# Two mixture-of-experts stages: the down-projection turned round and split like the up-projection, gates applied as broadcast rows

## The diff under test

In both stages the down-projection now holds the weights and moves the hidden tile, so that its result lies with the 128 features on the partitions and 512 rows of x as columns. Both operands are split into f32r halves: for each chunk of a unit GpSimd copies the hidden tile to its high half, VectorE subtracts it to get the low half, and TensorE runs three matmuls of 512 columns, as in the up-projection. The gates are transposed, stored to DRAM, and for each unit a row of 512 gates is loaded back, broadcast to all partitions. VectorE multiplies the result by that row and adds it to an accumulator in the turned layout, in two instructions of 512 columns (for a shared expert one); once a turn TensorE transposes the accumulator back and VectorE adds it into x. The bias b2 is now a column that VectorE adds, not a matmul. Weights arrive raw into buffers for 8 experts (layer 1) or 4 (layer 3); ScalarE makes the high half and GpSimd the low half of both weight matrices, 4 experts ahead of the units and the others between them. The layer 3 weights are no longer loaded after the layer 1 experts but by the queue of the masked attention of layer 3 and by the stage itself, shared experts first. The gates are computed after the first split of x, and the splits of the later turns are made between units. Loops over units are unrolled. Buffers are taken in another order so that all of it fits.

The core of the diff:

```diff
+    k.attention1.close()
+def order_of_experts(shared):
+    return list(range(8, 8 + shared)) + list(range(8))
+def load_expert(k, sp, tag, at):
+    e = order_of_experts(2 if tag == "e3" else 0)[at]
+    for j, source in enumerate(("L3_W1", "L3_W2") if tag == "e3" else ("L1_up_w", "L1_down_w")):
+        sp.dma_start(k.raw[tag][at % len(k.raw[tag])][:, j, :], k.d[source][:, e, :]).then_inc(k.raw_in[tag], 16)
...
     E = RE + shared
-    UPS, DOWNS, XTS = (2, 3, 6), (4, 5), (0, 7)
-    NU, ND = len(UPS), len(DOWNS)
+    UPS, DOWNS, XTS, GATES, BACK = (2, 3, 6, 0), (4, 5), (0, 7), 1, 7
...
+    ORDER = order_of_experts(shared)
+    UNITS = [(i, e) for i in range(TURNS) for e in ORDER]
...
-        x_high, x_low = sb("x_high", [P, TURNS, N], F32R, c=KINDS), sb("x_low", [P, TURNS, N], F32R, c=KINDS)
-        first_high, first_low = sb("first_high", [P, E, 512], F32R), sb("first_low", [P, E, 512], F32R)
-        h = sb("h", [P, 4, N], c=2)
+        x_high, x_low = sb("x_high", [P, 2, N], F32R, c=KINDS), sb("x_low", [P, 2, N], F32R, c=KINDS)
+        raw, raw_in = k.raw[tag], k.raw_in[tag]
+        first_high, second_high, first_low, second_low = (sb(n, [P, E, 512], F32R) for n in ("first_high", "second_high", "first_low", "second_low"))
+        h, h_high, h_low = sb("h", [P, 4, N], c=2), sb("h_high", [P, 4, N], F32R, c=2), sb("h_low", [P, 4, N], F32R, c=2)
...
+            @block.sync
+            def _(sp):
+                for at in range(RAW, min(E, RAW + EARLY)):
+                    sp.wait_ge(w_low, 2 * (at - RAW) + 2)
+                    load_expert(k, sp, tag, at)
+                sp.wait_ge(gT_r, 1)
+                for j in range(TURNS):
+                    sp.dma_start(row_of_gates[:, j * N:(j + 1) * N], gateT[j * GP:(j + 1) * GP, :]).then_inc(stored, 16)
+                sp.wait_ge(stored, 16 * TURNS)
+                for n, (i, e) in enumerate(UNITS):
+                    if n >= 1 and n - 1 + RAW + EARLY < E:
+                        sp.wait_ge(w_low, 2 * (n - 1 + EARLY) + 2)
+                        load_expert(k, sp, tag, n - 1 + RAW + EARLY)
+                    if e >= RE:
+                        continue
+                    m = ROUTED.index(n)
+                    if m >= NG:
+                        sp.wait_ge(done, ROUTED[m - NG] + 1)
+                    sp.dma_start(gate_row[m % NG][:], row_of_gates[e, i * N:(i + 1) * N].partition_broadcast(P)).then_inc(rows_in[m % NG], 16)
+            def lows(pool, at):
+                e = ORDER[at]
+                for j, (high, low) in enumerate(((first_high, first_low), (second_high, second_low))):
+                    pool.wait_ge(w_high, 2 * at + j + 1)
+                    nc.gpsimd.tensor_tensor(low[:, e, :], raw[at % RAW][:, j, :], as_f32(high[:, e, :]), ALU.subtract).then_inc(w_low, 1)
...
-                with pool.Fori(0, E) as e:
-                    pool.wait_ge(w_high, e + 1)
-                    of = lambda x: flat(x[:, bass.ds(e, 1), :])
-                    nc.gpsimd.tensor_tensor(of(first_low), of(first), as_f32(of(first_high)), ALU.subtract).then_inc(w_low, 1)
+                for at in range(EARLY):
+                    lows(pool, at)
+                for n in range(len(UNITS)):
+                    for c in range(4):
+                        pool.wait_ge(act_r, 4 * n + c + 1)
+                        if n >= 2 and c == 0:
+                            pool.wait_ge(dn_ps, n - 1)
+                        nc.gpsimd.tensor_copy(h_high[n % 2][:, c, :], h[n % 2][:, c, :]).then_inc(high_r, 1)
+                    if n + EARLY < E:
+                        lows(pool, n + EARLY)
...
+            def split(v, order, j):
+                tt, ts = nc.vector.tensor_tensor, nc.vector.tensor_scalar
+                v.wait_ge(xT_r, j + 1)
+                if j >= 2:
+                    v.wait_ge(up_ps, 4 * E * (j - 1))
...
+            def low_halves(v, n):
+                for c in range(4):
+                    v.wait_ge(high_r, 4 * n + c + 1)
+                    nc.vector.tensor_tensor(h_low[n % 2][:, c, :], h[n % 2][:, c, :], as_f32(h_high[n % 2][:, c, :]), ALU.subtract).then_inc(low_r, 1)
+            def evict(v, order, n):
+                i, e = UNITS[n]
+                opening = e == ORDER[0]
+                out, mine = k.bank[DOWNS[n % ND]][:], acc[i % 2]
+                v.wait_ge(dn_ps, n + 1)
+                if opening and i >= 2:
+                    v.wait_ge(back_ps, i - 1)
+                offset = w["L3_b2"][:, e:e + 1] if bias else 0.0
+                if e >= RE and opening:
+                    ins = nc.vector.tensor_scalar(mine, out, offset, None, ALU.add)
+                elif e >= RE:
+                    ins = nc.vector.scalar_tensor_tensor(mine, out, offset, mine, ALU.add, ALU.add)
+                else:
+                    m = ROUTED.index(n)
+                    v.wait_ge(rows_in[m % NG], 16 * (m // NG + 1))
+                    order.mark(nc.vector.scalar_tensor_tensor(mine if opening else scaled, out, offset, gate_row[m % NG][:], ALU.add, ALU.mult))
+                    order.settle()
+                    if not opening:
+                        order.mark(nc.vector.tensor_tensor(mine, mine, scaled, ALU.add))
+                        order.settle()
+                    v.sem_inc(done, 1)
+                    ins = None
+                if ins is not None:
+                    order.mark(ins)
+                    order.settle()
+                    v.sem_inc(done, 1)
+                if e == ORDER[-1]:
+                    v.sem_inc(acc_r, 1)
+            def join(v, i):
+                v.wait_ge(back_ps, i + 1)
+                xs = k.x[:, i * T:(i + 1) * T, :]
+                nc.vector.tensor_tensor(xs, xs, k.bank[BACK][:].rearrange("p (t d) -> p t d", t=T), ALU.add).then_inc(joined, 1)
...
+                split(v, order, 0)
+                gates(v, order)
+                for n, (i, e) in enumerate(UNITS):
+                    low_halves(v, n)
+                    if n >= 1:
+                        evict(v, order, n - 1)
+                    if n % E == 1 and i >= 1:
+                        join(v, i - 1)
+                    if n % E == 2 and i + 1 < TURNS:
+                        split(v, order, i + 1)
...
-                gates(v, last_order)
-                last_order.close()
-                with v.Fori(0, TURNS) as i:
-                    nc.vector.tensor_copy(gate_now[:], gate[:, bass.ds(i * T, T), :]).then_inc(now_r, 1)
-                    v.wait_ge(now_r, i + 1)
-                    for e in range(E):
-                        if bias and e == E - 2:
-                            v.wait_ge(gT_ps, i + 1)
-                            nc.vector.tensor_copy(gateT[:], k.bank[1][0:E, 0:N]).then_inc(gT_r, 1)
-                        v.wait_ge(dn_ps, i * E + e + 1)
-                        for t in range(T):
-                            xt = flat(k.x[:, bass.ds(i * T + t, 1), :])
-                            ins = nc.vector.scalar_tensor_tensor(xt, k.bank[DOWNS[e % ND]][:, t * P:(t + 1) * P], gate_now[:, t, e:e + 1], xt, ALU.mult, ALU.add)
-                        ins.then_inc(done, 1)
-                        v.wait_ge(done, i * E + e + 1 + ND)
...
+                def highs(act, at):
+                    e = ORDER[at]
+                    act.wait_ge(raw_in, 32 * (RAW if at < RAW else E if at >= RAW + EARLY else min(E, RAW + EARLY)))
+                    for j, high in enumerate((first_high, second_high)):
+                        nc.scalar.copy(high[:, e, :], raw[at % RAW][:, j, :]).then_inc(w_high, 1)
+                for at in range(EARLY):
+                    highs(act, at)
...
+                for at in range(EARLY, RAW):
+                    highs(act, at)
+                for n, (i, e) in enumerate(UNITS):
+                    if n == 2:
+                        act.wait_ge(gT_ps, 1)
+                        nc.scalar.copy(gateT[:], k.bank[GATES][:]).then_inc(gT_r, 1)
+                    for c in range(4):
+                        act.wait_ge(up_ps, 4 * n + c + 1)
+                        if n >= 2 and c == 0:
+                            act.wait_ge(dn_ps, n - 1)
+                        u = e * 4 + c
+                        nc.scalar.activation(h[n % 2][:, c, :], k.bank[UPS[(4 * n + c) % NU]][:], act_fn, bias=w["L3_b1"][:, u:u + 1] if bias else 0.0).then_inc(act_r, 1)
+                    if n + RAW < E:
+                        highs(act, n + RAW)
...
-            def down(pe, i, e):
-                pe.wait_ge(done, i * E + e + 1)
-                pe.wait_ge(act_r, i * E * 4 + e * 4 + 4)
-                gated = bias and e == E - 1
-                if gated:
-                    pe.wait_ge(gT_r, i + 2)
+            def up(pe, n):
+                i, e = UNITS[n]
+                kind = 0 if e >= RE else KINDS - 1
+                pe.wait_ge(halves, i + 1)
+                pe.wait_ge(w_low, 2 * ORDER.index(e) + 1)
+                for c in range(4):
+                    u = 4 * n + c
```

(117 more changed lines are left out.)

110 lines of the change are left out of this document (53 added, 57 removed).

## The computation

```python
def _L1_ffn_ref(x, router_w, up_w, down_w):      # 8 experts, 4 kept, 128 -> 512 -> 128
    router_logits = jnp.einsum('bsd,de->bse', x, router_w)
    routing_weights = jax.nn.softmax(router_logits, axis=-1)
    topk_weights, topk_indices = jax.lax.top_k(routing_weights, K)
    topk_weights = topk_weights / jnp.sum(topk_weights, axis=-1, keepdims=True)
    h = jnp.einsum('bsd,edh->bseh', x, up_w)
    h = jax.nn.gelu(h)
    expert_outputs = jnp.einsum('bseh,ehd->bsed', h, down_w)
    gathered = jnp.take_along_axis(expert_outputs, topk_indices[:, :, :, None], axis=2)
    return jnp.sum(topk_weights[:, :, :, None] * gathered, axis=2)
...
    # layer 3: 8 routed experts, 2 kept by sigmoid scores, and 2 shared ones, with biases b1, b2
    h_s = _experts_mlp(u, g_shared, W1_s, b1_s, W2_s, b2_s).sum(axis=-2)
...
    return u + h_s + h_r
...
    x = x + _L1_ffn_ref(_layernorm(x, axis=-1), L1_ffn_router_w, L1_ffn_up_w, L1_ffn_down_w)
...
    x = x + _L3_ffn_ref(_layernorm(x, axis=-1), ...)
```

## Where the time went without the edit

| what | before |
|---|---|
| median of three runs | 1517.56 us |
| the profiled execution, its own time | 1518.38 us |
| its span in the trace | 1516.5 us |
| granted TensorE clock over the span | 0.888 of full speed |
| TensorE busy (share of the span) | 1180.2 us (78%) |
| VectorE busy | 790.1 us (52%) |
| ScalarE busy | 611.9 us (40%) |
| GpSimd busy | 352.4 us (23%) |

### One profiled run, no edit

The page is one execution under the profiler, slowest core; times in us unless marked ns, Lnnn a source line. Parts: engine busy times, 40 slices in busy tenths (PEclk is TensorE's granted clock), DMA queues, the critical chain, the costliest instruction groups (busy, mean ns, idle before and its releaser), DMA issues. The chain is left out here.

```text
span 1516.5 us, 24529 instructions
## 1 busy us (share of the span) xinstructions
PE 1180.2 (78%) x8062; PEld 910.5 (60%) x8066; DVE 790.1 (52%) x2640; ACT 611.9 (40%) x1407; POOL 352.4 (23%) x442
## 2 busy tenths in 40 slices
PE   3763489999999599999635858243888669999998
PEld 3551256666666499999632525231444358998997
DVE  3556547777777631111485853595777484112111
ACT  1334545555554244443133533011555633444342
POOL 1210026666667500000150016370000040000000
PEclk9885679999999799999876979655999969999999
DMA  4250000000000000000353200017111000000000
GB/s 137 60 191 0 17 12 1 1 2 2 1 1 2 1 1 1 0 0 0 138 153 134 89 2 0 29 34 224 27 53 48 2 0 1 1 0 0 0 0 28
DMA packets 48669, 52.77 MB, mean 35 GB/s; under 512 B 6532, under 2 KB 43416, under 8 KB 47201
## 3 DMA queue, kind: packets, MB, share of 16 engines
q1 hardware_dynamic: 48592, 51.83, 10.7%
HBM read 37.69 MB, written 14.91 MB: 35 GB/s over the span
## 5 line engine op out<-in xcount | busy, mean ns | idle before, releaser
L1121 DVE SCALAR_TENSOR_TENSOR x_stream<-bank,e_gate_now,x_stream 128x128 f32 x288 | 81.1, 345 | 357.1 <-PE bank L1167 337.8
L1149 ACT ACTIVATE e_h<-bank,w_L_b 128x512 f32<-128x512 f32 x160 | 106.4, 689 | 152.2 <-PE bank L1199 152.2
L1652 ACT ACTIVATE L_prob<-bank 128x512 f32<-128x512 f32 x192 | 112.6, 602 | 116.7 <-PE bank L1692 115.2
L1167 PE MATMUL bank<-w_L_W,e_h 128*128 128x128 f32 x1280 | 155.3, 280 | 4.8 <-DVE x_stream L1121 2.8
L1167 PEld LDWEIGHTS bank<-w_L_W,e_h 128*128 128x128 f32 x1280 | 152.1, 195 | 9.5 <-DVE x_stream L1121 3.2
L1621 DVE TENSOR_REDUCE L_nmax<-bank 128x2 f32<-128x512 f32 x192 | 123.1, 684 | 26.1 <-PE bank L1682 24.8
L1682 PE MATMUL bank<-L_ks,L_qs 128*128 128x256 bf16 x384 | 81.6, 299 | 53.1 <-DMA L_ks<-L_stack 43.7
L1149 ACT ACTIVATE e_h<-bank 128x512 f32<-128x512 f32 x128 | 76.4, 599 | 113.8 <-PE bank L1199 107.7
L1197 PE MATMUL bank<-e_x_high,e_first_high 128*128 x288 | 119.5, 415 | 1.0 <-DVEq L1098 1.0
L1167 PEld LDWEIGHTS bank<-down_w,e_h 128*128 128x128 f32 x1024 | 118.6, 192 | 2.2
L880 ACT ACTIVATE ca_prob<-ca_sm,ca_mx 128x128 f32<-128x128 f32 (+1 forms) x256 | 112.9, 446 | 15.3 <-DVE ca_mx L837 15.3
(11 more groups left out here) (338 smaller groups left out, 2169.9 us busy)
## 6 DMA issues: line engine op xcount, KB each, us to landing
L_stack<-L_parts SPq DMA_DIRECT2D x48, 256.0 KB, 3.0
w_L_W<-in_L_W SPq DMA_DIRECT2D x2, 2560.0 KB, 11.5
L_qs<-L_stack SPq DMA_DIRECT2D x8, 432.0 KB
L_ks<-L_stack SPq DMA_DIRECT2D x8, 432.0 KB
L_qs<-L_stack SPq DMA_DIRECT2D x8, 396.0 KB
L_ks<-L_stack SPq DMA_DIRECT2D x8, 396.0 KB
up_w<-in_L_up_w SPq DMA_DIRECT2D x1, 2048.0 KB, 9.3
down_w<-in_L_down_w SPq DMA_DIRECT2D x1, 2048.0 KB, 13.8
```

The lines of the kernel that those rows point to most:

```text
L1121: ins = nc.vector.scalar_tensor_tensor(xt, k.bank[DOWNS[e % ND]][:, t * P:(t + 1) * P], gate_now[:, t, e:e + 1], xt, ALU.mult, ALU.add)
L1149: nc.scalar.activation(h[e % 2][:, c, :], k.bank[UPS[u % NU]][:], act_fn, bias=w["L3_b1"][:, u:u + 1] if bias else 0.0).then_inc(act_r, 1)
L1167: ins = nc.tensor.matmul(o, h[e % 2][:, c, t * P:(t + 1) * P], second[:, e, c * P:(c + 1) * P], start=(c == 0), stop=(c == 3 and not gated))
L1652: nc.scalar.activation(flat(prob[h % NP][:]), k.bank[BE[h % 2]][:], ACT.Exp, scale=SCALE).then_inc(ex_r, 1)
```

## A guess before measuring

TensorE was taken to bound both expert stages. 75 us off the path, less about 6 us for turns and tails, about 3 for gate rows and a few for raw loads, gave 1453 us, between 1432 and 1500.

## On the chip

Run time went down by 1.8%.

The changed kernel takes 1490.74 us (median of five runs, 1483.18 to 1492.59) against 1517.56 us; the ratio to the kernel before is 0.9822, with a 95% interval of 0.9803 to 0.9841. That is 27 us less, not the 65 us forecast. The time lies inside the stated range of 1432 to 1500 us, near its upper end. The profiled execution, with 1483.18 us, is the shortest of the five: its causal attention began with a granted clock of 0.83 where the profiled execution of before had 0.71, and the stretch up to the layer 1 experts came out 6.9 us shorter, with no changed stage in it.

The account below looks back on a forecast made before the run.

Parts of the forecast that it names:

- the dense stretches: Expert stages of layers 1 and 3: 195 us becomes 170, 264 us becomes 214, together 75 us off the path.
- what comes back: Eight turns' transposes and joins plus longer tails (about 6 us), first gate rows (about 3), raw loads (a few us).
- a few us in all: Expert stages: ten units carry two GpSimd subtractions of 1.27 us while weights are split, making 5.9 us a unit.
- VectorE at about 4.1 us a unit: Expert units: four subtractions and two eviction steps of 0.68 us each on VectorE, under 5.5 us a unit.
- its way to a slower kernel: Expert units: GpSimd's copy or VectorE-GpSimd interference makes chunks 1.7 us, units 6.8, time near 1550 us; slower had chance 0.13.
- The heads were forecast 3 us longer in all: Ahead of the first down-projections: the wait for the first gate rows through DRAM, about 3 us.
- The wait for the first gate row: Expert stages: the first gate rows come through DRAM, adding about 3 us to the path.
- The raw loads ahead of the masked attention: Layer 3's masked attention: raw weight loads ahead of it put a few us back on the path.

## Looking back

### Why the prediction was right in direction and wrong in size

**The main cause of the measured outcome.** TensorE's unit fell, because twelve f32r matmuls of 512 columns (2.72 us) replaced 32 passes in f32 (3.49 us): in layer 3 a unit went from 6.3 to 5.44 us. From the first to the last down-projection the two stages now take 177.0 and 229.7 us instead of 196.5 and 264.9, 54.7 us less. About half of that came back elsewhere: by the traces the heads of the two stages (the work ahead of the first down-projection) became 15 us longer and the Fourier stage with the masked attention 11 us. The forecast put the dense stretches at 75 us less and what comes back at 10 us, and 27 us are left of its 65.

**The forecast of the dense stretches was right in steady state and wrong for the first turn.** It put them at 170 and 214 us. With every step at its steady length they would take 171 and 215 us. But 6 us in layer 1 and 15 us in layer 3 are lost in the first turn, where VectorE and GpSimd also have the weight splits, the split of the next x and, in layer 3, the normalise-and-add block beside the units. The forecast had "a few us in all" for GpSimd's weight splits, and nothing for VectorE's splits of the next x and its normalise-and-add block, which it left out without a reason. Without the normalise-and-add block the layer 3 stage was 8.5 us shorter; with GpSimd's copies left out the two first turns lost 9 us instead of 21; with both left out, and the early weight loads, they lost nothing.

**The step that failed: VectorE at about 4.1 us a unit, with room for everything else.** The forecast took 0.68 us for each of VectorE's six instructions in a unit, four subtractions and two steps of adding the result, and so saw 1.3 us of room under TensorE's 5.4. In the run the subtraction took 0.93 us and VectorE was busy 93.8 of 100 us in steady state. With GpSimd's copies taken out it took 0.70 us, VectorE was busy 74 of 100 us, and the kernel gained 8 us, although TensorE's steady unit stayed the same length. With a third of the down-projection's matmuls left out the kernel gained only 5 us: in the turns without extra work on VectorE a unit did fall to 4.53 us, but in the others VectorE fell behind and TensorE waited. So the steady units still fitted, beside GpSimd's copies, but VectorE had next to no room for the one-off work of the first turns, and that became waits of TensorE. Of the 38 us by which the gain fell short, the first turns are 21, the heads 12 and the attention about 8, as far as stretches of single traces can be added.

The Trainium skill, SBUF — State Buffer, section "Who interferes with whom", states that a VectorE instruction with two SBUF inputs contends with a GpSimd instruction that reads SBUF, and that one with at most one SBUF input, outside the two-port modes, does not. By that rule the subtraction should stretch beside GpSimd's copies, and the step that reads the result from PSUM and multiplies it by the gate row should not; the trace agrees: 0.93 us with GpSimd's copies against 0.70 us without them for the first, and for the second, in layer 1, 0.68 us with them and 0.69 us without. The addition into the accumulator, with both inputs in SBUF, took 0.91 and 0.69 us. The forecast did name VectorE and GpSimd getting into each other's way as its way to a slower kernel, and priced it as a chunk of 1.7 us instead of 0.8; the copy took 0.92 us, and what cost time was VectorE, which the forecast's sum had as free.

**The heads were forecast 3 us longer in all and became 15 us longer.** Before, the first down-projection needed only the gelu. Now its last third needs low halves that VectorE makes after the gates, and the gate transposes stand ahead of it. With the transposes moved behind it (and in layer 1 ScalarE's later weight splits behind the first units), the first down-projection of layer 1 started 7 us earlier and ended no earlier, and the kernel was 12 us slower than the changed one. VectorE's order of work sets the end of that down-projection. The wait for the first gate row, for which the forecast did allow 3 us, shows as 2.9 us on VectorE in layer 1.

**The raw loads ahead of the masked attention were forecast to cost a few us, of which the sum holds hardly more than 1; the stretch of Fourier stage and masked attention became 10.8 us longer.** With the loads at the end of the queue it was 6 us shorter again. They delayed the landing of one small store (a wait of 8.5 us, where it was 2.6 us in the kernel before) that TensorE then waited for. About 4 us more come from slower stores of the attention's stack, whose reason is open.

**The remainder adds up.** With GpSimd's copies, the normalise-and-add block and the early loads all taken out, the kernel took 1466.57 us. That is 13.6 us above the forecast of 1453; the longer heads (19 us in all by that run's trace, where 3 were allowed for) and the slower stores (4 us) are more than enough for it, as that run is also spared the work that it leaves out. What that run shows is therefore the size of the losses together; a kernel that does all the work and avoids them was not tried.

### What to carry to other kernels

When work moves off the busiest engine, price what the helpers do together, not each alone: a two-input VectorE instruction beside GpSimd copies took a third longer here, and a budget of 4.1 us under 5.4 became nearly a tie. Before counting on steady state, walk through the head and the first turn, where splits, gates and one-off blocks queue on the same helper. A bulk load put ahead of a chain of small transfers can cost that chain its landing time, even if the queue has time to issue both: here it was 8.9 us for a store that took 2.0 us without it.

### What was not expected of the hardware

GpSimd's rounding copy of 128x512 took 0.61 us at its shortest (of 288) and 0.92 us on average beside VectorE, and its weight split of that size 1.40 to 1.45 us where it took 1.27 us in the kernel before: the slowing is mutual. Leaving out a third of the matmuls made a turn of layer 3 longer (57.5 instead of 55.2 us): VectorE fell behind, TensorE waited in most units and then 3.6 us at the turn's end, and the next unit took 5.3 us with no wait, at a granted clock of 0.85, where it takes 4.53 us at the full clock.
